# Three of eight heads of each gathered row weighed by ScalarE, in two layers of a graph network

**Profiler page.** One profiled execution on the slowest core, in us unless ns is written; L12 is line 12 of the kernel. 1 busy time (PEld: TensorE's weight loads), 2 busy tenths in 40 slices (PEclk: granted clock), 3 DMA queues, 4 the chain that ended last, 5 costly groups with the idle time before them and its releaser, 6 DMA issues. The chain is left out here.

```text
span 4175.4 us, 58974 instructions
## 1 busy us (share of the span) xinstructions
PE 2675.7 (64%) x11768; PEld 1748.0 (42%) x11769; DVE 2913.3 (70%) x8785; ACT 538.9 (13%) x1337; POOL 2433.3 (58%) x2215
## 2 busy tenths in 40 slices
PE   0455655548546567335565656888888768777773
PEld 0344444437423333323333333444445644444441
DVE  4555555533447678645565847999998679999997
ACT  0122222211100000100000020000001222222220
POOL 1588888860577774257777517766760065555541
PEclk9877777769768888567777777999999779999996
DMA  4899999974455665045555318777880045545451
GB/s 146 209 174 175 172 174 173 174 137 123 141 174 182 185 183 119 27 150 176 183 182 179 83 66 262 251 242 251 250 229 21 29 141 150 150 141 150 140 126 43
DMA packets 342698, 653.61 MB, mean 157 GB/s; under 512 B 67767, under 2 KB 189475, under 8 KB 341410
## 3 DMA queue, kind: packets, MB, share of 16 engines
q0 software_dynamic: 153600, 335.68, 35.3%
q1 hardware_dynamic: 188866, 315.31, 23.7%
HBM read 519.60 MB, written 132.35 MB: 156 GB/s over the span
## 5 line engine op out<-in xcount | busy, mean ns | idle before, releaser
L1484 DVE TENSOR_TENSOR acc<-acc,psum 128x264 f32 (+2 forms) x1664 | 804.6, 484 | 40.5 <-PE psum L1390 29.1
L733 POOL DMA_INDIRECT sums<-acc,index x416 | 648.2, 1558 | 190.4 <-issue 110.4
L1262 POOL DMA_INDIRECT gat_e_got<-table,src_u x416 | 399.6, 961 | 283.7 <-PE psum L1390 186.6
L1390 PE MATMUL psum<-gat_got,gat_hot 128*128 128x512 f32 (+1 forms) x1664 | 523.2, 440 | 58.4 <-DVE gat_got L1462 46.9
L1262 POOL DMA_INDIRECT gat_got<-table,src_u x416 | 434.0, 1043 | 188.3 <-issue 110.0
L1262 POOL DMA_INDIRECT gat_b_got<-table,src_u x416 | 411.1, 988 | 225.3 <-POOLq L967 98.8
L1262 POOL DMA_INDIRECT gat_a_got<-table,src_u x416 | 411.1, 988 | 134.2 <-issue 90.8
L1390 PE MATMUL psum<-gat_b_got,gat_b_hot 128*128 128x258 f32 x832 | 306.4, 479 | 205.6 <-DVE gat_b_got L1462 198.1
L1390 PE MATMUL psum<-gat_a_got,gat_a_hot 128*128 128x264 f32 x832 | 312.9, 487 | 188.1 <-DVE gat_a_got L1462 183.2
L794 PE MATMUL psum<-equal,hot_w 128*128 128x128 f32 x832 | 187.2, 395 | 365.3 <-DVE hot_w L757 365.3
L1390 PEld LDWEIGHTS psum<-gat_got,gat_hot 128*128 128x128 f32 x1664 | 287.1, 194 | 301.8 <-issue 219.5
(11 more groups left out here) (467 smaller groups left out, 4841.8 us busy)
## 6 DMA issues: line engine op xcount, KB each, us to landing
ids_rows<-src_ids SPq DMA_DIRECT2D x104, 256.0 KB
hot_tab<-ones_d SPq DMA_DIRECT2D x104, 256.0 KB
gat_a_hot<-hot_tab SPq DMA_DIRECT2D x52, 512.0 KB
gat_b_hot<-hot_tab SPq DMA_DIRECT2D x52, 512.0 KB
gat_hot<-hot_tab SPq DMA_DIRECT2D x52, 512.0 KB
gat_e_hot<-hot_tab SPq DMA_DIRECT2D x52, 512.0 KB
sums<-zero SPq DMA_DIRECT2D x8, 1664.0 KB
dst_r<-dst_rows SPq DMA_DIRECT2D x104, 128.0 KB
```

The costliest lines, as they stand in the source:

```text
L733: pool.indirect_dma_start(sums[j], bass.IndirectOffsetOnAxis(ap=index[:, s, j:j + 1], axis=0), val[:, s, j * D:(j + 1) * D], None, compute ...
L1262: pool.indirect_dma_start(got[:, tile % RING, :], None, table[C], bass.IndirectOffsetOnAxis(ap=src_u[:, tile:tile + 1], axis=0),).then_inc ...
L1390: ins = PE.matmul(sums_of(s)[:, cut], hot_of(tile), got[:, tile % RING, cut], start=True, stop=True)
L1484: V.tensor_tensor(sums, sums, sums_of(tile % SLOTS)[:, 0:R], ALU.add).then_inc(ran.sem, 1)
```

**Old kernel.**

- median of 3 runs: 4163.65 us
- the profiled execution: 4177.18 us, span 4175.4 us, granted TensorE clock 0.825
- VectorE busy: 2913.3 us (70%)
- TensorE busy: 2675.7 us (64%)
- GpSimd busy: 2433.3 us (58%)
- ScalarE busy: 538.9 us (13%)

**Task.**

```python
# third layer: 8 heads of 64
e = s_src[src] + s_tgt[tgt]
e = jnp.where(e >= 0, e, NEG_SLOPE * e)
m = jax.ops.segment_max(e, tgt, num_segments=n)
ex = jnp.exp(e - m[tgt])
denom = jax.ops.segment_sum(ex, tgt, num_segments=n)
out = jax.ops.segment_sum(h[src] * (ex / (denom[tgt] + 1e-16))[:, :, None], tgt, num_segments=n)
...
# fourth layer: 8 heads of 32, and a term of the edge's features
alpha = jnp.einsum('ehd,hd->eh', h_src, a_src) + jnp.einsum('ehd,hd->eh', h_dst, a_dst)
enc = jax.nn.relu(edge_attr @ edge_W.T + edge_b).reshape(-1, H, D)
alpha = alpha + jnp.sum(enc * h_dst, axis=-1)
alpha = jnp.where(alpha >= 0, alpha, 0.2 * alpha)
amax = jax.ops.segment_max(alpha, dst, num_segments=n)
ex = jnp.exp(alpha - amax[dst])
...
out = jax.ops.segment_sum(h_src * attn[..., None], dst, num_segments=n)
```

**Change tried.** In layers with more than four heads (the third and fourth) VectorE weighs heads 3 to 7 in its one instruction, and ScalarE weighs heads 0 to 2 in three instructions, in its program ahead of the rectifying and softmax work that belongs to the same tile. TensorE's product waits for both. In all attention layers ScalarE exponentiates the rescaling factor before the scores of the chunk, with a signal of its own.

```diff
+            W = C // H
+            BY_ACT = 0 if H <= 4 else 3
...
                             pe.wait_ge(ready.sem, ready.at(tile + 1))
+                            if BY_ACT:
+                                pe.wait_ge(ready_a.sem, ready_a.at(tile + 1))
...
                     @block.scalar
                     def _(act):
+                        def weigh(tile):
+                            k = chunk_of(tile)
+                            if tile == starts[k]:
+                                act.wait_ge(exped.sem, exped.at(k + 1))
+                            rows_got = got[:, tile % RING, :]
+                            for h in range(BY_ACT):
+                                ins = A.activation(rows_got[:, h * W:(h + 1) * W], rows_got[:, h * W:(h + 1) * W], ACT.Copy,
+                                                   scale=rows_got[:, C + h:C + h + 1])
+                            ins.then_inc(ready_a.sem, 1)
...
                                 act.wait_ge(shifted.sem, shifted.at(k + 1))
+                                if k >= 1:
+                                    A.activation(f[:, :], fd[:, :], ACT.Exp, scale=goes_on[:, starts[k]:starts[k] + 1],
+                                                 ).then_inc(f_exped.sem, 1)
...
-                                if k >= 1:
-                                    ins = A.activation(f[:, :], fd[:, :], ACT.Exp, scale=goes_on[:, starts[k]:starts[k] + 1])
                                 ins.then_inc(exped.sem, 1)
...
                         for k in range(K):
                             for j in range(sizes[k]):
+                                if BY_ACT:
+                                    weigh(starts[k] + j)
                                 if FE:
                                     for p in pairs_in(lookups_at(k, j)):
                                         rectify(p)
...
-                            view = rows_got[:, 0:C].rearrange("p (h d) -> p h d", h=H)
-                            V.tensor_tensor(view, view, rows_got[:, C:C + H].unsqueeze(2).broadcast_to([P, H, C // H]), ALU.mult,
+                            view = rows_got[:, BY_ACT * W:C].rearrange("p (h d) -> p h d", d=W)
+                            V.tensor_tensor(view, view,
+                                            rows_got[:, C + BY_ACT:C + H].unsqueeze(2).broadcast_to([P, H - BY_ACT, W]), ALU.mult,
                                             ).then_inc(ready.sem, 1)
...
                             elif step == "rescale" and k >= 1:
-                                dve.wait_ge(exped.sem, exped.at(k + 1))
+                                dve.wait_ge(f_exped.sem, f_exped.at(k))
```

More of the change, by code:

```diff
@@ L1131, in attend_phase @@
         def attend_phase(L, ed_tab, parts_2):
[L1132 to L1137, removed]
+            (ready, ready_a, summed, ran, found, looked, added, q_added, leaked, looped, z_turned, fwd_done, bwd_done, rows_turned,
+             rows_in, tiles_scanned, carried, met_packed, cols_turned, cols_in, left_met, topped, top_turned, shifted, exped, f_exped,
+             f_made, f_spread, rescaled, acc_zeroed, pair_found, rectified, multiplied, q_summed, split, feats_set) = signals(
+                "attend", "ready ready_by_act summed ran_on found looked added q_added leaked looped z_turned fwd_done bwd_done "
+                "rows_turned rows_in tiles_scanned carried met_packed cols_turned cols_in left_met topped top_turned shifted exped "
+                "f_exped f_made f_spread rescaled acc_zeroed pair_found rectified multiplied q_summed we_split feats_set")
             hot_in, pens_in, hot_t_in = hs[0:3], hs[3:5], hts
@@ L1624, in attend_phase @@
                 sig.phase_ends(K)
-            for sig in (f_made, f_spread, rescaled):
+            for sig in (f_exped, f_made, f_spread, rescaled):
                 sig.phase_ends(K - 1)
+            if BY_ACT:
+                ready_a.phase_ends(T)
             acc_zeroed.phase_ends(1)
```

**Effect.** Run time went up by 6.7%.

The changed kernel takes 4445.44 us (median; 4431.10 to 4462.08) against 4164.84 us for the kernel before in the same comparison: a ratio of 1.067, 95% interval 1.065 to 1.069. The change costs 281 us. The direction and the layer were forecast. The size was not: 85 us were forecast, and the time lies above the range.

What follows compares the result with a forecast made beforehand. The prediction took VectorE, with TensorE close behind, to bound the third layer and ScalarE's queue to matter in the fourth. It summed 4164 - 45 + 130 = about 4249 us, range 4185 to 4325.

Steps and rivals of the forecast that it cites:

- the loop was priced with durations of the full clock: Fourth layer: product start to rectifying 1.66 us, rectifying 0.60, three small ScalarE instructions 0.72, second product 0.71, lookup about 0.1.
- 3.8 us per pair: Fourth layer: forecast time of the closed loop per pair of tiles, against 3.44 before; 75 us more over 208 pairs.
- the softmax steps: Fourth layer: ScalarE's softmax steps, hidden so far, would lie on the loop; some 2 us in each of 28 chunks, 55 us.
- the forecast of 85 us: Whole kernel: net loss forecast, from 45 us less in the third layer and 130 us more in the fourth.
- The forecast loop: Fourth layer: product, pair, rectifying, weighing and next product in a closed loop; 715 us before plus 130 us forecast.
- the forecast of 130 us: Fourth layer: loss forecast from the closed loop, 75 us for the pairs and 55 us for the softmax steps.
- ScalarE rectifies a pair before it can weigh the next tile: Fourth layer: ScalarE's queue order makes the next product wait for ScalarE, closing a loop of 3.8 us per pair.
- Three small instructions take 0.72 us: Fourth layer: ScalarE's three weighing instructions per tile at 0.24 us each, taken from two in 0.48 us.
- The third layer keeps about half of 82 us: Third layer: VectorE saves 0.2 us a tile, 82 us over 416 tiles; about half is kept, 45 us less.
- The limit named beforehand: Third layer: TensorE, busy 564 us, is close behind VectorE; its product takes two 649 ns passes over 512 columns.
- The factor first gives back a few us: Exponentiating the rescaling factor first may give back a few us, within the error of the sum.

**Why the direction was right and the size wrong.**

**The main cause.** In the fourth layer ScalarE weighs a tile only after it has rectified the features of the pair that TensorE made after the tile before. TensorE's product waits for that weighing. Product, pair, rectifying, weighing and the next product form a closed loop, in which TensorE stands idle 1.36 us in a pair of tiles without softmax work; with such gaps TensorE was granted a mean clock of 0.67 of full speed in that layer instead of 0.94, and the longer products lie on the loop too. The tile loop of the fourth layer went from 715 to 1023 us, while the third layer gained 31. With ScalarE's weighing moved ahead of the rectifying by one tile, and nothing else changed, the fourth loop took 702 us at a clock of 0.94 and the kernel 4122.5 us: 323 us less than the changed kernel, and 38 less than the kernel before.

**The step that failed: the loop was priced with durations of the full clock.** The prediction took 1.66 us from a product's start to the rectifying and 0.71 us for a second product, from a stretch at 2.4 GHz, and so came to 3.8 us per pair and, with the softmax steps, 130 us more. It did not ask what the idle time that it had itself put on TensorE does to the clock. At the high clock the sum was near: when eight filler products per pair kept TensorE busy in the idle time, with the loop still closed, the clock was 0.98 and the layer took 856 us, 141 more than before. The remaining 1023 - 856 = 167 us are the clock. They are most of the 196 us by which the forecast of 85 us fell short; the third layer gained 14 us less than forecast, and the loop at the high clock cost 11 us more. The kernel's slices of 40 us show the same without any experiment (here the instructions of the tile ring; after the length come the busy us and the instructions of each engine, and the last three numbers are the clock, the DMA share and GB/s):

```profile
3680.00:3720.00 40.00, 16.13 (x32) 7.29 (x32) 5.20 (x17) 10.87 (x48) 14.37 (x16) 0.62 0.35 97
...
3920.00:3960.00 40.00, 14.48 (x40) 6.46 (x39) 6.36 (x21) 13.02 (x57) 18.28 (x19) 0.91 0.39 111
3960.00:4000.00 40.00, 14.14 (x38) 6.43 (x38) 5.84 (x19) 13.56 (x58) 18.23 (x19) 0.91 0.45 125
...
4080.00:4120.00 40.00, 15.93 (x32) 7.06 (x32) 5.21 (x17) 10.40 (x46) 15.21 (x16) 0.63 0.35 97
```

ScalarE has three weighing instructions per tile, so 48 of its instructions are some 16 tiles in 40 us (2.5 us each) at a clock of 0.62, and 57 or 58 are 19 tiles (2.1 us each) at 0.91. The forecast loop, (715 + 130) / 416 = 2.03 us a tile, is close to what the kernel does where the clock is high.

That the forecast of 130 us came so near to the 141 at the high clock is partly luck: two of its terms were off and cancelled. It took 3.8 us for every pair, 75 us more over 208 pairs, and 2 us of softmax steps on the loop in each of 28 chunks, 55 us. In the kernel with the fillers a pair without softmax work took 3.59 us, and a chunk of eight pairs 32.51 us (from the first to the last line here; ScalarE's timeline, start and duration first):

```profile
3792.95 0.60 ACT L1435 ACTIVATE gat_e_enc<-psum 128x512 f32<-128x512 f32 x1 [2.75 <-PE psum L1349]
...
3796.53 0.60 ACT L1435 ACTIVATE gat_e_enc<-psum 128x512 f32<-128x512 f32 x1 [1.72 <-PE psum L1349]
...
3800.12 0.60 ACT L1435 ACTIVATE gat_e_enc<-psum 128x512 f32<-128x512 f32 x1 [1.73 <-PE psum L1349]
...
3825.46 0.60 ACT L1435 ACTIVATE gat_e_enc<-psum 128x512 f32<-128x512 f32 x1 [2.73 <-PE psum L1349]
```

Taking 8 * 3.59 = 28.7 us for the pairs leaves 3.8 us for the softmax steps. By this estimate the pairs cost 31 us (208 pairs at 3.59 instead of 715/208 = 3.44) and the softmax steps 107 us, 138 in all. The pair was forecast too long because the second tile's product adds 0.64 us to the loop (3721.29 to 3721.93 in the changed kernel), and not 0.71 for the product and 0.1 for a lookup.

The Trainium skill's page "TensorE: Matmul & The Clock Gate" (section "A second HAM failure mode: psum-queue depth-cycling") describes a kernel that cycles through PSUM banks and whose TensorE idles briefly between groups of products, so that the clock swings between two levels and throughput falls. The trace agrees on the swing, while no run here tests the PSUM banks: the same product takes 0.68 us at 3721.29 and 1.22 us at 3703.07, in neighbouring chunks, and the longest single wait of the product in this layer is 1.9 us.

**"ScalarE rectifies a pair before it can weigh the next tile": right.** That was read from the order of the program, not from busy shares. ScalarE was busy only 153 of 715 us in that layer, and still the order cost 308.

**"Three small instructions take 0.72 us": right.** Three weighings of 128x32 take 0.73 us from the first start to the last end. The trace gives 308 ns for each one, but they overlap: the starts are (0.73 - 0.308) / 2 = 0.21 us apart. The Trainium skill's page "VectorE: DVE Perf Modes" (section "The TRN2 errata — SBUF-src ops pay a fixed extra latency per instruction") gives ScalarE 224 cycles plus the elements at 1.2 GHz, which is an estimate of (224 + 32) / 1.2 = 213 ns and meets the 0.21 us between starts, not the duration of 308 ns. By either number half of the columns would not take half of the time: 128x64 took 332 ns and 128x32 308.

**"The third layer keeps about half of 82 us": right in kind, a little high.** VectorE's weighing fell from 678 to 480 ns a tile, 82 us over 416 tiles as forecast, and its busy time from 625 to 552 us. The layer gained 31 us in the changed kernel, and 28 us with the weighing in the third layer alone, where the forecast was 45. With the weighing in the third layer alone the kernel took 4136.3 us against 4160.5, a ratio of 0.994. The limit named beforehand held: TensorE was busy 564 of 643 us before and 530 of 612 after, and its share did not move (0.88 and 0.87). There ScalarE waits for TensorE only at a few softmax steps of a chunk, so no loop closes on every tile.

**"The factor first gives back a few us": nothing was found.** Alone it measured 4163.4 us against 4160.5, a ratio of 1.001 (0.999 to 1.002).

**What to carry to other kernels.**

Work that moves to an idle engine also moves into that engine's queue: before pricing it by duration, write down what stands ahead of it there and what that waits for. If that chain leads back to the consumer of the moved work, a loop closes, and doing the moved work one step earlier in the queue can open it again (here 4445 us became 4122). And where a change puts gaps into TensorE's stream, price its durations at the low clock as a second case: here the clock more than doubled the loss.

**What was not expected of the hardware.**

Eight extra products per pair, 1568 in all, made the kernel 165 us faster (4280.2 instead of 4445.4 us), because the clock of the fourth layer rose from 0.67 to 0.98. TensorE's share of busy time was 0.71 at the clock of 0.67 and 0.76 in the kernel that weighs one tile ahead, where the clock was 0.94; busy shares that look alike stood beside very different clocks. Note that busy time itself grows when the clock falls: the same 3048 instructions were busy 562 us before and 725 us after, so TensorE's busy share (0.79 before) says little about its load unless the clock is read beside it.

The same closed loop, with the same gaps of 1.36 us, also ran at the high clock for a while in the changed kernel:

```profile
3440.00:3800.00 360.00, 259.63 (x1046) 0.62 0.35 98
...
3922.00:3944.00 22.00, 12.89 (x79) 8.42 (x79) 16.42 (x48) 11.73 (x45) 9.94 (x11) 1.00 0.38 107
```

(The first line counts TensorE alone.) TensorE was busy 72% of the first stretch, at a clock of 0.62, and 59% of the second, at 1.00. In one chunk the products turned short near 3719.4, when TensorE had worked without a pause since 3715.26, and long again near 3729.6, after three gaps of 1.36 us; later, from 3953 to 3965, they stayed short through four such gaps. The fillers show that filling the gaps brings the clock back. Why some chunks keep the high clock with their gaps unfilled stays open.
